# A key maximum in two parts for the linear attention of a graph network with experts, and f32 rows to the experts

## The edit

- The context of a layer is made in two parts. Tiles 0 to 19 use the column maximum of four groups (KX part 0, row KR[0]); their context is closed, and VectorE copies it to C1. Tiles 20 to 24 use the maximum of all groups (KR[1]), in a freshly opened context. `mid` joins them: C1 * exp(max0 - max1) + PSUM, with FADE as the factor. The maxima are rounded to f16 first.
- The last group's norm, transposes, splits and key products move into `keys`, between its tiles 0 to 13; `head(l + 1, 0)` runs inside the last body, ahead of its y products.
- The f16 high half of exp(k) is made by ScalarE in place of VectorE.
- Rows to the experts are f32 (the same 1032 bytes each), written by the norm directly into ROW; the split into halves is done behind the expert's transposes. The routing takes 11 chained VectorE steps a group in place of 16.

```diff
@@ -66,8 +66,14 @@
-    KQ_AT = range(6, 16, 2)
-    KX_AT = 15
+    NT1 = T - TG
+    ZS2_AT = range(1, 1 + TG)
+    ZT2_AT = range(3, 3 + TG)
+    ZL2_AT = range(4, 4 + TG)
+    KM2_AT = range(9, 9 + 2 * KD)
+    KR2_AT = KM2_AT[-1] + 1
+    KQ_AT = range(7, 17, 2)
+    KX_AT = 16
     KN_AT = range(17, 17 + TG)
@@ -107,7 +113,7 @@
 Z1L = ZB[:, KD * N:2 * KD * N].rearrange("p (k n) -> p k n", k=KD)
-ROW = ZB[0:P, :].rearrange("p (t n) -> p t n", t=T)
+ROW = ZB[0:P, :].bitcast(f32).rearrange("p (t n) -> p t n", t=T)
 ROWI = ZB[0:P, :].bitcast(i32).rearrange("p (t n) -> p t n", t=T)
...
@@ -717,9 +729,12 @@
-    def head(l):
-        act.wait_ge(kr_mm, l + 1)
-        act.activation(KR[0:1, :], PT[0][0:1, 0:D], ACT.Copy, scale=-1.0).then_inc(kr_done, 1)
+    def head(l, part):
+        act.wait_ge(kr_mm, l * 2 + part + 1)
+        act.activation(KR[part][0:1, :], PT[0][0:1, 0:D], ACT.Copy, scale=-1.0).then_inc(kr_done, 1)
+        if part == 1:
+            act.wait_ge(kx_done, l * 3 + 3)
+            act.activation(FADE[:, :], KXD[:, :], ACT.Exp, scale=SCALE / WS).then_inc(kr_done, 1)
@@ -727,6 +742,8 @@
         act.wait_ge(ctx_mm, n + 1)
+        act.wait_ge(exp_done, n + 1)
+        act.activation(EH[:, b, :], EF[:, b, :], ACT.Copy, scale=ES).then_inc(ehk_done, 1)
         act.activation(VH[:, b, :, 0:128], halves(PA[b][0:P, D:2 * D]), ACT.Copy, scale=1.0 / WS).then_inc(vh_done, 1)
...
@@ -851,8 +874,6 @@
         body(l, G - 1, l * G + G - 1, final, last=True, ahead=False)
-        for j in range(TG * (not final)):
-            z1_hi(G - 1, T + (l * G + G - 1) * TG, j)
...
@@ -890,9 +910,9 @@
-    def rows_high(e):
-        act.wait_ge(et_mm, e * 2 + 1)
-        act.activation(BTH, PT[0][:, :].bitcast(f16)[:, 0:KD * CP].rearrange("p (k n) -> p k n", k=KD), ACT.Copy).then_inc(bt_hi, 1)
+    def rows_high(e, k):
+        act.wait_ge(et_mm, e * 2 + k + 1)
+        act.activation(BTH[:, k, :], PT[k][:, 0:CP], ACT.Copy).then_inc(bt_hi, 1)
...
@@ -1053,16 +1074,27 @@
-    def head(l):
-        dve.wait_ge(km_read, (l + 1) * G * 2 * KD)
-        dve.tensor_reduce(KX[:, :], KM[:, :, :], AX.X, ALU.max).then_inc(kx_done, 1)
+    def head(l, part):
+        ch = Chain(dve, d_kx, l * 2 + part, 1)
+        dve.wait_ge(km_read, (l * G + G - 1 + part) * 2 * KD)
+        ch(dve.tensor_reduce(KXH[:, part, :], KM[:, :, 0:2 * (G - 1 + part)], AX.X, ALU.max))
+        dve.tensor_copy(KX[:, part, :], KXH[:, part, :]).then_inc(kx_done, 1)
+        if part == 1:
+            dve.wait_ge(kx_done, l * 3 + 2)
+            dve.tensor_tensor(KXD[:, :], KX[:, 0, :], KX[:, 1, :], ALU.subtract).then_inc(kx_done, 1)
+        ch.end()
+
+    def first_part(l):
+        dve.wait_ge(ctx_end, l * 2 + 1)
+        for h in range(KD):
+            ins = dve.tensor_copy(C1[:, h, :], PC[h][:, 0:129])
+        ins.then_inc(c1_done, 1)
...
         dve.wait_ge(ctx_mm, n + 1)
-        dve.tensor_scalar(EH[:, b, :], EF[:, b, :], ES, None, ALU.mult).then_inc(d_kv, 1)
-        dve.wait_ge(d_kv, n + 1)
+        dve.wait_ge(ehk_done, n + 1)
         dve.scalar_tensor_tensor(EL[:, b, :], EF[:, b, :], ES, EH[:, b, :], ALU.mult, ALU.subtract).then_inc(el_done, 1)
@@ -1070,13 +1102,15 @@
-        ch = Chain(dve, d_mid, l, 1)
-        dve.wait_ge(ctx_end, l + 1)
+        ch = Chain(dve, d_mid, l, 2)
+        dve.wait_ge(ctx_end, l * 2 + 2)
+        dve.wait_ge(kr_done, l * 3 + 3)
         for h in range(KD):
-            ins = dve.reciprocal(RS[:, h:h + 1], PC[h][:, 128:129])
+            ins = dve.scalar_tensor_tensor(C1[:, h, :], C1[:, h, :], FADE[:, h:h + 1], PC[h][:, 0:129], ALU.mult, ALU.add)
         ch(ins)
+        ch(dve.reciprocal(RS[:, :].unsqueeze(2), C1[:, :, 128:129]))
         for h in range(KD):
-            dve.scalar_tensor_tensor(CN[:, h, :], PC[h][:, 0:128], RS[:, h:h + 1], BM[:, :],
+            dve.scalar_tensor_tensor(CN[:, h, :], C1[:, h, 0:128], RS[:, h:h + 1], BM[:, :],
                                      ALU.mult, ALU.mult).then_inc(cn_done, 1)
@@ -1200,6 +1234,8 @@
         unit(it, 2 * NF - 1)
+        if last and not final:
+            head(l + 1, 0)
         if not last:
...
@@ -1384,11 +1423,22 @@
     def keys(l):
-        head(l)
-        dve.wait_ge(rt_done, (l + 1) * 2)
-        dve.tensor_copy(B1C[:, :], B1N[:, :])
+        z1_stats(G - 1, l * G - 1)
         for t in range(T):
             kv(l, t, t % 2)
+            if t == 0:
+                dve.wait_ge(rt_done, (l + 1) * 2)
+                dve.tensor_copy(B1C[:, :], B1N[:, :])
+            if t in ZS2_AT:
+                z1(G - 1, ZS2_AT.index(t))
+            if t in ZL2_AT:
+                z1_low(G - 1, T + (l * G - 1) * TG, ZL2_AT.index(t))
+            if t in KM2_AT:
+                km(G - 1, l * G + G - 1, KM2_AT.index(t), PT)
+            if t == KM2_AT[-1]:
+                head(l, 1)
+            if t == NT1:
+                first_part(l)
             if t < PEEL:
@@ -1412,15 +1462,6 @@
         body(l, G - 1, l * G + G - 1, final, last=True, ahead=False)
-        if final:
-            return
-        z1_stats(G - 1, l * G + G - 1)
-        for j in range(TG):
-            z1(G - 1, j)
-        for j in range(TG):
-            z1_low(G - 1, T + (l * G + G - 1) * TG, j)
-        for u in range(2 * KD):
-            km(G - 1, (l + 1) * G + G - 1, u)
...
@@ -1473,7 +1511,7 @@
             t = g * TG + j
-            dve.tensor_scalar(V[:, j, :], X[:, t, :], MV0[:, t, 0:1], DNT[:, 0, t:t + 1], ALU.subtract,
+            dve.tensor_scalar(ROW[:, t, 0:D], X[:, t, :], MV0[:, t, 0:1], DNT[:, 0, t:t + 1], ALU.subtract,
                               ALU.mult).then_inc(zf_done, 1)
@@ -1482,33 +1520,26 @@
         r = lambda n: R1[:, n, c]
-        lg, l1, l2 = LG[:, c, :], L1[:, c, :], L2[:, c, :]
+        l1, l2, hot = L1[:, c, :], L2[:, c, :], LG[:, c, :]
+        lg = lg_out(g)
         dve.wait_ge(lg_mm, g + 1)
-        cf(dve.tensor_copy(lg, lg_out(g)))
         cf(dve.tensor_reduce(r(0), lg, AX.X, ALU.max))
...
         cf(dve.tensor_reduce(r(1), l1, AX.X, ALU.max))
-        cf(dve.tensor_tensor(lg, l1, bc(r(1)), ALU.is_equal))
-        dve.tensor_copy(OE[:, c, :], lg).then_inc(oe_done, 1)
-        dve.wait_ge(row_hi, g + 1)
-        dve.wait_ge(zf_done, (g + 1) * TG)
-        dve.tensor_tensor(ROW[:, c, D:2 * D], (ZN, ZN2)[g % 2][:, :, :], ROW[:, c, 0:D], ALU.subtract).then_inc(row_done, 1)
-        cf(dve.tensor_tensor(l1, lg, be(IOE[:, :]), ALU.mult))
-        cf(dve.tensor_reduce(r(3), l1, AX.X, ALU.add))
+        dve.tensor_tensor(OE[:, c, :], l1, bc(r(1)), ALU.is_equal).then_inc(oe_done, 1)
+        cf(dve.tensor_tensor(hot, l1, bc(r(1)), ALU.is_equal))
+        cf(dve.tensor_scalar(r(3), r(1), -float(CP), float(CP * EX - 1), ALU.mult, ALU.add))
         dve.wait_ge(es_done, g + 1)
         cf(dve.tensor_reduce(r(2), l2, AX.X, ALU.add))
-        cf(dve.reciprocal(r(2), r(2)))
-        dve.tensor_copy(ROW[:, c, 2 * D:2 * D + 2].bitcast(f32), r(2).unsqueeze(2)).then_inc(row_done, 1)
+        dve.reciprocal(ROW[:, c, D:D + 1], r(2).unsqueeze(2)).then_inc(row_done, 1)
         dve.wait_ge(pos_mm, g + 1)
-        cf(dve.tensor_tensor(l1, pos_out(g), lg, ALU.mult))
+        cf(dve.tensor_tensor(l1, pos_out(g), hot, ALU.mult))
         cf(dve.tensor_reduce(r(4), l1, AX.X, ALU.add))
-        cf(dve.tensor_scalar(r(5), r(4), float(C), None, ALU.is_le))
-        cf(dve.scalar_tensor_tensor(r(0), r(4), -1.0, r(3), ALU.add, ALU.add))
-        cf(dve.tensor_scalar(r(1), r(5), -BIG, BIG, ALU.mult, ALU.add))
-        cf(dve.tensor_tensor(SIX[:, c], r(0), r(1), ALU.add))
-        dve.sem_inc(route_done, 1)
+        cf(dve.tensor_scalar(r(5), r(4), float(C), BIG, ALU.is_gt, ALU.mult))
+        cf(dve.tensor_tensor(r(0), r(4), r(3), ALU.add))
+        dve.tensor_tensor(SIX[:, c], r(0), r(5), ALU.add).then_inc(route_done, 1)
@@ -1533,11 +1564,12 @@
-        dve.wait_ge(et_mm, e * 2 + 2)
-        dve.tensor_copy(BTL, PT[1][:, :].bitcast(f16)[:, 0:KD * CP].rearrange("p (k n) -> p k n", k=KD)).then_inc(bt_lo, 1)
+        for k in range(KD):
+            dve.wait_ge(bt_hi, e * KD + k + 1)
+            dve.tensor_tensor(BTL[:, k, :], PT[k][:, 0:CP], BTH[:, k, :], ALU.subtract).then_inc(bt_lo, 1)
         dve.wait_ge(slot_in, (e + 1) * 32)
-        dve.tensor_scalar(TIX[:, ds(e * NCT, NCT)].unsqueeze(2), BS[:, :, RW - 2:RW].bitcast(f32), float(N), None, ALU.add)
-        dve.tensor_scalar(PW[:, ds(e * NCT, NCT)].unsqueeze(2), BS[:, :, 2 * D:2 * D + 2].bitcast(f32), 1.0 / WS, None,
+        dve.tensor_scalar(TIX[:, ds(e * NCT, NCT)].unsqueeze(2), BS[:, :, D + 1:D + 2], float(N), None, ALU.add)
+        dve.tensor_scalar(PW[:, ds(e * NCT, NCT)].unsqueeze(2), BS[:, :, D:D + 1], 1.0 / WS, None,
                           ALU.mult).then_inc(pw_done, 1)
...
@@ -1681,24 +1713,37 @@
-    def head(l):
-
-        pe.wait_ge(kx_done, l + 1)
-        pe.wait_ge(agg_done, l * G * NQ + 1)
+    def head(l, part):
+
+        pe.wait_ge(kx_done, l * 3 + part + 1)
+        if part == 1:
```

(120 more changed lines are left out.)

## The computation

```python
def _linear_attn(x, Wq, Wk, Wv, Wo, bo):
    scale = DH ** (-0.25)
    q = softmax(split(x @ Wq) * scale, axis=-1)
    k = softmax(split(x @ Wk) * scale, axis=-2)     # over all 3125 rows
    v = split(x @ Wv)
    context = einsum('bhnd,bhne->bhde', k, v)
    out = einsum('bhnd,bhde->bhne', q, context)
    return out @ Wo + bo

for i in range(4):
    h = layernorm(x, ln1_g[i], ln1_b[i])
    x = x + _linear_attn(h, Wq[i], Wk[i], Wv[i], Wo[i], bo[i])
    h = layernorm(x, ln2_g[i], ln2_b[i])
    x = x + gelu(h @ W1[i] + b1[i]) @ W2[i] + b2[i]

# experts
x = layernorm(x)                                    # 3125 rows
idx = argmax(softmax(x @ gate_w + gate_b)); prb = its probability
pos = cumsum of one_hot(idx) at idx, less 1; kept = pos < C
buf[idx, pos] = x                                   # [8, C, 256], C = 489
ybuf = relu(buf @ w1 + b1) @ w2 + b2
y = ybuf[idx, min(pos, C - 1)] * (prb * kept)
```

## Baseline

| | |
|---|---|
| median of 3 runs | 1739.8 us (1736.71 to 1740.25) |
| the profiled execution's own time | 1736.9 us |
| its span in the trace | 1735.2 us |
| TensorE (PE) busy | 1458.6 us, 84% of the span |
| VectorE (DVE) busy | 1250.5 us, 72% |
| ScalarE (ACT) busy | 768.8 us, 44% |
| GpSimd (POOL) busy | 672.7 us, 39% |
| mean granted clock of TensorE | 0.931 |
| chain that ended last | PE 54%; DVE 18%; issue 9%; ACT 6% |

### Its profile

The page is one execution under the profiler, slowest core; times in us unless marked ns, Lnnn a source line. Parts: engine busy times, 40 slices in busy tenths (PEclk is TensorE's granted clock), DMA queues, the critical chain, the costliest instruction groups (busy, mean ns, idle before and its releaser), DMA issues.

```text
span 1735.2 us, 35967 instructions
## 1 busy us (share of the span) xinstructions
PE 1458.6 (84%) x11885; PEld 1171.4 (68%) x11885; DVE 1250.5 (72%) x3806; ACT 768.8 (44%) x1706; POOL 672.7 (39%) x816
## 2 busy tenths in 40 slices
PE   4876689899797998997889899887999897569995
PEld 3654467787665776785668787655888776447764
DVE  7468778777676787875868787677777759847774
ACT  6554454344342445542344344343444422247763
POOL 2000254355500444452014445500455522438987
PEclk9999889999999998998989999989999997579998
DMA  5002331122210111122101212300123431464541
GB/s 133 1 25 59 93 116 56 50 61 62 86 39 13 50 56 50 56 62 61 51 11 56 60 55 62 92 10 1 56 62 93 106 49 49 121 182 112 148 111 27
DMA packets 70824, 114.68 MB, mean 66 GB/s; under 512 B 20291, under 2 KB 50823, under 8 KB 70649
## 3 DMA queue, kind: packets, MB, share of 16 engines
q0 software_dynamic: 33936, 68.55, 14.4%
q1 hardware_dynamic: 36712, 43.97, 8.8%
HBM read 97.25 MB, written 17.78 MB: 66 GB/s over the span
## 4 chain that ended last, share of the span: by engine, by line
PE 54%; DVE 18%; issue 9%; ACT 6%; DVEq 1%; DMA 0%; POOL 0%; POOLq 0%; ACTq 0%; SPq 0%
PE PA L1611 25%; PE PH L1611 16%; PE PC L1891 3%; ACT HFB L764 2%; DVE HLB L1564 2%; PE PC L1710 1%; DVE ZN L973 1%; PE PT L1770 1%; DVE HLB L1146 1%; PE PT L1749 1%; PE PT L1681 1%; ACT HHB L761 1%; ACT HFB L906 1%; PE PA L1760 1%; PE PA L1671 1%
## 5 line engine op out<-in xcount | busy, mean ns | idle before, releaser
L628 POOL DMA_INDIRECT GB<-node_table,IB x400 | 395.4, 989 | 91.3 <-issue 74.8
L1611 PE MATMUL PH<-Z2B,W1H 128*128 128x250 f16 (+2 forms) x1536 | 355.5, 320 | 26.3 <-DVE Z2B L1137 16.6
L626 POOL TENSOR_TENSOR PPAD<-PPAD 128x1 f32<-128x1 f32 x200 | 46.3, 232 | 646.3 <-PE PC L1891 636.4
L1611 PE MATMUL PA<-W2H,HHB 128*125 128x256 f16 (+1 forms) x928 | 253.5, 273 | 1.0
L1611 PE MATMUL PA<-W2H,HLB 128*125 128x256 f16 (+1 forms) x928 | 252.9, 273 | 0.0
L1611 PE MATMUL PA<-W2L,HHB 128*125 128x256 f16 (+1 forms) x928 | 252.9, 273 | 0.0
L1611 PE MATMUL PH<-Z2B,W1L 128*128 128x375 f16 (+2 forms) x768 | 245.3, 319 | 0.0
L1611 PEld LDWEIGHTS PH<-Z2B,W1H 128*128 128x128 f16 x1536 | 144.0, 100 | 118.1 <-issue 32.7
L761 ACT ACTIVATE HHB<-PH,B1C 128x375 f16<-128x375 f32 (+1 forms) x320 | 167.6, 524 | 79.0 <-PE PH L1611 77.3
L750 ACT ACTIVATE Z2B<-PT 128x250 f16<-128x250 f32 x100 | 34.3, 379 | 367.3 <-PE PT L1770 367.1
L1146 DVE TENSOR_TENSOR HLB<-HFB,HHB 128x375 f16<-128x375 f32 (+1 forms) x320 | 150.9, 481 | 26.6 <-ACT HFB L764 26.1
(11 more groups left out here) (309 smaller groups left out, 3471.6 us busy)
## 6 DMA issues: line engine op xcount, KB each, us to landing
AB<-in_L_ffn_w SPq DMA_DIRECT2D x8, 1024.0 KB, 9.5
ZB<-in_L_ffn_w SPq DMA_DIRECT2D x8, 1024.0 KB, 8.8
GB<-node_table,IB POOLq DMA_INDIRECT x400
SW<-in_L_mix_W SPq DMA_DIRECT2D x4, 1024.0 KB, 7.1
HHB<-in_L_mix_W SPq DMA_DIRECT2D x4, 1024.0 KB, 5.9
dispatched<-OH POOLq DMA_DIRECT2D x16, 249.9 KB, 5.7
QTB<-dispatched SPq DMA_DIRECT2D x8, 451.5 KB
X<-in_x SPq DMA_DIRECT2D x5, 560.0 KB
```

The lines of the kernel that those rows point to most:

```text
L626: pool.tensor_tensor(PPAD[:, 2 + q:3 + q], PPAD[:, 0:1], PPAD[:, 1:2], ALU.add)
L628: pool.indirect_dma_start(out=GB[:, s, i, :], out_offset=None, in_=TAB, in_offset=bass.IndirectOffsetOnAxis(ap=IB[:, 2 * q + i:2 * q + i + ...
L1611: ins = pe.matmul(o, st(a, c), mv(b, c), start=(start and n == 0), stop=(stop and n == 3 * k - 1), **kw)
```

## Measured

Run time went down by 1.7%.

The changed kernel takes 1708.75 us (median of 3 runs, 1708.43 to 1710.33) against 1739.8; the ratio is 0.9829, 95% interval 0.9807 to 0.9851. The profiled execution's span fell from 1735.2 to 1706.4 us. The forecast was 1709. The total is thus as forecast, but its parts are not.

What follows compares the result with a forecast made beforehand. At the three turns between layers TensorE was taken as bound by a serial chain, not its own work. 1739.8 - 27 (turns) + 4 (cast, merging) - 8 (before experts) + 1 (expert transposes) = 1709.8; said 1709, range 1692 to 1725.

Steps and rivals of the forecast that it cites:

- serial chain: Third turn: TensorE waits for the last group's norm, then transposes, key maxima and maximum row; 14.6 us until first key tile.
- slow clock: After the third turn's wait, key products run slowly, 0.63 us each for 0.38 later; costs some 2 us more.
- the first context: At each turn context(0) still waits about 2.5 us, as VectorE does the statistics before the first exponential's split.
- moved products: Transposes and key products moved between the key tiles at each turn, some 2.3 us at full clock.
- collisions: Key stage with TensorE busy 50.8 us of 55 and VectorE 45.2; charged 3 us per turn.
- the merging of the contexts: Joining the two contexts adds about 0.5 us in each of four layers, 2 us.
- 8 us won: Before the experts, VectorE's row subtraction, copies and small operations go, about 2.5 us a group; 8 counted of 12.
- 1 given back: At the experts, the rows' transposes in f32, then high and low in series, cost about 1 us.
- the positions and the scatters: Before the experts, TensorE's positions and the scatters, 1.2 to 2.3 us each, still end the chain.
- The forecast's way to the other side: Key tiles 0.4 us slower over 100, freed VectorE time before experts hidden behind TensorE: 40 us back, 1745 us; slower 0.04.
- +4: Moved cast in the first keys stage may cost 2 us, plus merging of two contexts in four layers, 2 us.
- 0.93 for faster: Chance that the whole kernel gets faster, 0.93, beside same 0.03 and slower 0.04.

Runs made afterwards that it cites:

- 775: Kernel before with only the f16 high half of exp(k) made by ScalarE instead of VectorE, group loop at 775 to 1073; 1727.8 us, ratio 0.9946.
- 801: Changed kernel with the f16 high half of exp(k) made by VectorE again, group loop at 801 to 1099; 1717.56 us, ratio 0.9882.

## Review

### Why the total was right and the parts were not

The main cause of the 31 us is double. Some 15 to 19 us come from VectorE's group loop standing ten instructions earlier in its program, which the forecast had not at all; about 15 us come from the three turns between layers, net of what they put on the bodies ahead of them, for which it had 27. The f32 rows won about 3.7 us in the traces, and the first keys stage with what surrounds it lost 8.

**Unforeseen: the place of a loop.** Before the change VectorE stood 4.5 to 4.6 us at the branch back of its group loop in each of three layers, TensorE waited 5.8 us for the norm behind it and had the half clock (granted clock 0.50) for 7 to 10 us, and that passage took 53.8 us where it now takes 47.5; three times, 19.0 us. With ten memsets at the start of the changed kernel, which put the loop back where it stood before, the stands came back (4.66, 4.45, 4.43 us) and the time rose from 1708.75 to 1723.84 us, by its ratio to the kernel before from 0.9829 to 0.9925. In the kernel before, moving the cast alone, which shifts the loop by 18 instructions, made all three vanish. The instruction queue moved 86 to 89 packets in the four kernels with stands and 71 to 74 in the three without: about five more in each of three layers. From 640 to 707 us, the loop's second pass, it moved 5 packets before and none after the change.

The Trainium skill, in "Runtime: NRT & Kernel Launch", Instruction fetch mechanics, says that a branch whose target is not among the code held must wait for a load of that code; the trace agrees in kind, with these packets and 4.58 us beside it. The same section gives what is held as 32 KiB, 512 instructions, for most engines, refilled in blocks of 256. This loop has 298, so by size alone it would fit, and yet it stands or doesn't by its place. An estimate from the section's figures: 298 instructions touch two blocks of 256, or three, by where they begin, and three are more than is held. A block that begins somewhere from 1081 to 1090 would fit the loops at 775 and 783 without a stand and those at 793 and 801 with one; the last layer's loop of 219 can touch two at most and had none. No run placed the edges, and the shorter stand at 801 stays open.

**Turns: priced nearly right, with a cost in the last body left out.** The forecast gave 14.6 us of serial chain and 2 us of slow clock per turn, and took off 2.5 for the first context, 2.3 for moved products and 3 for collisions: 9 each, 27 in all. From the last graph product to the first key row the kernel went from 17.2 us to 1.2, 16 won for 16.6, and the first context waited 2.65 us, as said. The key stages grew by 7.2, 8.4 and 6.8 us, near the 7.8 taken off; of the 8.4 some 1.6 is slow clock, with 0.50 granted from 793.5 to 796.9 us, just behind a wait of TensorE of 2.66 us. What follows the last key row, with the merging of the contexts forecast at 0.5, grew by 1.3, 0.9 and 0.7. So the three turns gave 22.8 us, where the forecast's figures make 24.9.

The missed term is the last body, which takes the first head ahead of its y products; the forecast put it at nothing. TensorE waits for the maximum, which VectorE makes only when the last hidden tiles are done. In the first of these bodies the y products begin 2.74 us after the last hidden product, before the change 0.11 us, and then run 3.4 us at half clock (0.42 us each for 0.27). The last group's passage grew from 35.7 us to 40.3, 38.6 and 38.6, 10.4 us in all. Against the kernel with the cast alone moved, which has the old last body and no stands, the three bodies are 10.1 us longer. The timeline of TensorE shows the wait, here in the second layer:

```profile
771.22 0.60 PE L1722 MATMUL PT<-ID,KX 128*1 128x128 f32 x4 [1.94 <-DVE KX L1081]
```

In the sum over the bodies small gains elsewhere take some of it back: without the stands they grew by 8.2 us (19.0 less the 10.8 they gave). 22.8 - 8.2 is 14.6 us for the turns, against 27.

**The moved cast: the sign was right, the size was not.** The forecast said that in the first keys stage VectorE and ScalarE alternate, so a cast moved from one to the other gains nothing and may cost 2 us. They do alternate, but the cast costs more in its new place: alone it lengthened the stage from 80.4 to 84.7 us, and taking it back in the changed kernel gave 3.5 (84.9 to 81.4). VectorE's wait for ScalarE in that stage went from 10.3 us to 27.2 with the cast alone and 28.1 in the changed kernel, while ScalarE's for VectorE fell only from 42.6 to 36.1 and 36.5: VectorE now sits idle through exp and cast in series (0.38 and 0.42 us on ScalarE; the cast took VectorE 0.30). The start of the stage, with two heads in series, took 2.0 us more, and the stretch behind it 1.4 us; the merging of the contexts, forecast at 0.5 us a layer, is in that stretch.

**Rows to the experts: half of what was said.** Forecast 8 us won and 1 given back. Measured by stretches 5.0 won (113.0 to 108.0) and 1.3 given back; made alone in the kernel before, the f32 rows gave a ratio of 0.9983, 2 to 3 us. VectorE did lose its work (93.5 to 81.9 us busy in the stretch), but over half of that came back as waits, for ScalarE's exponentials of the gate even more than for TensorE's positions. Waits of VectorE in the stretch after the change (us, times, longest):

```profile
DVE R L1535 <- ACT SKV L886: 4.5, 4, 2.4
...
DVE SKV L1538 <- PE PC L1916: 3.2, 2, 2.1
```

and before it:

```profile
DVE R L1501 <- ACT SKV L865: 0.5, 1, 0.5
DVE SKV L1505 <- PE PC L1872: 0.5, 1, 0.5
```

The forecast had named the positions and the scatters, not the exponentials. The longest wait for the positions is the last group's:

```profile
1481.05 0.20 DVE L1538 TENSOR_TENSOR SKV<-PC,SKV 125x40 f32<-125x40 f32 x1 [2.15 <-PE PC L1916]
...
1481.91 0.17 DVE L1542 TENSOR_TENSOR SIX<-R 125x5 int32<-125x5 f32 x1
```

**The sum.** The forecast's terms were -27, +4, -8 and +1. The traces have -14.6 for the turns, +8.0 and +0.4 for the first stage and the last layer, -3.7 for the rows, and -19.0 for the stands. The forecast hit by luck: an unforeseen gain made up for what the change gave less.

**The rival and the chances.** The forecast's way to the other side, tiles 0.4 us slower over 100 key tiles and no gain before the experts, was given 1745 us; its own figures make 1709.8 + 40 + 8 = 1757.8. The key stages grew by 4.5 and 22.4 us over the 100 tiles, 0.27 a tile, of which the later stages' share was priced. The 0.93 for faster goes with a change that is clear of its interval; against a line of 2%, the 1.7% measured and the 1.8% forecast would both be the same, which had 0.03.

### What to carry to other kernels

Before a difference is put down to the edit, look in both traces for idle time with no releaser just behind a loop's last row: code inserted or removed anywhere ahead of a loop can switch such a stand on or off (15 us here), and a few idle instructions ahead of everything test it. A serial chain that is taken out from between two stages returns partly as waits inside the neighbours; count what each of its steps must now wait for in its new place. Where two engines alternate over an item, a cast moved to the engine that feeds the other can lengthen the chain even when the receiving engine looks idle on average: 25 casts cost 4.3 us here.

### What the runs showed of the hardware

VectorE's loop of 298 instructions stood 4.4 to 4.7 us on branching back when it began at instruction 793 of its program, about 3.0 us at 801, and not at all at 783 and 775 (0.2 to 0.3 us between its rows). The loop has two passes, so this is its only branch back. The last layer's shorter loop, 219 instructions, had no stand. At 793 the stand began 1.4 to 1.6 us before the first packets of the instruction queue; at 801 one packet had started 0.3 to 0.6 us ahead of the stand. Where between 783 and 793 the edge lies, and why the stand is shorter at 801, was not tried.
